# Second layer: another order of spill fetches, x loads and y stores in the sync engine's queue

## The edit

Nothing but the order of calls in the sync engine's program changes. The number and size of transfers, their waits and their buffers stay. Load 3 goes behind fetches 2 and 3; fetches 4 and 5 go ahead of store 2 and load 4; fetch 7 goes ahead of store 3; load 6 goes ahead of fetch 8; load 7 goes ahead of fetches 10 and 11.

```diff
             store(0)
             load_again(2)
             store(1)
-            load_again(3)
             fetch(2)
             fetch(3)
+            load_again(3)
+            fetch(4)
+            fetch(5)
             store(2)
             load_again(4)
-            fetch(4)
-            fetch(5)
             fetch(6)
+            fetch(7)
             store(3)
             load_again(5)
-            fetch(7)
+            load_again(6)
             fetch(8)
-            load_again(6)
             store(4)
             fetch(9)
+            load_again(7)
             fetch(10)
             fetch(11)
-            load_again(7)
             store(5)
             store(6)
             store_last(GROUPS - 1)
```

## The program it belongs to

```python
def _L0_cond_ref(x, h0, Wx, Wh, b):
    xW = jnp.einsum('ntd,dh->nth', x, Wx) + b
    def step(prev_h, xw_t):
        next_h = jnp.tanh(xw_t + prev_h @ Wh)
        return (next_h, next_h)
    _, hs = jax.lax.scan(step, h0, jnp.swapaxes(xW, 0, 1))
    return jnp.swapaxes(hs, 0, 1)

def quant_linear(x, w, b):            # quantise x, w and b, then multiply
    xq, s_in = quant_act_uint8(x)     # one scale from the maximum of all of x
    wq, s_w = quant_weight_int8_perchannel(w)
    bq = quant_bias_int32(b, s_in, s_w)
    return jnp.einsum('btd,fd->btf', xq, wq) + bq

def _L0_ffn_ref(x, w1, b1, w2, b2):   # D = 512, F = 2048
    h = jax.nn.relu(quant_linear(x, w1, b1))
    return quant_linear(h, w2, b2)

x = x + _L0_ffn_ref(_L0_cond_ref(x, cond_1024, ...), ...)
```

## The kernel as it stood

| what | value |
| --- | --- |
| median of 3 runs | 471.6 us (470.42 to 471.89) |
| the profiled execution's own time | 470.56 us |
| its span | 468.4 us |
| TensorE matmul (PE) busy | 461.2 us, 98% of the span |
| VectorE (DVE) busy | 338.7 us, 72% |
| ScalarE (ACT) busy | 257.2 us, 55% |
| GpSimd (POOL) busy | 97.5 us, 21% |
| one fetch | 1,024 KB, median 10.8 us from issue to landing |
| bytes moved from 390.5 to 402.9 us | 221 GB/s, DMA engines busy 65% |
| bytes moved from 402.9 to 415.0 us | 293 GB/s, DMA engines busy 88% |
| bytes moved from 415.0 to 427.5 us | 380 GB/s, DMA engines busy 99% |

### Profiler output for the unedited kernel

One profiled execution on the slowest core, in us unless ns is written; L12 is line 12 of the kernel. 1 busy time (PEld: TensorE's weight loads), 2 busy tenths in 40 slices (PEclk: granted clock), 3 DMA queues, 4 the chain that ended last, 5 costly groups with the idle time before them and its releaser, 6 DMA issues. The chain is left out here.

```text
span 468.4 us, 9119 instructions
## 1 busy us (share of the span) xinstructions
PE 461.2 (98%) x3334; PEld 356.6 (76%) x3334; DVE 338.7 (72%) x568; ACT 257.2 (55%) x476; POOL 97.5 (21%) x69
## 2 busy tenths in 40 slices
PE   8999999999999999999999999999999999999997
PEld 3588888888999999999976444444444478888886
DVE  2789974566455445545777799999768989887985
ACT  0325554554233333323379788888885999924440
POOL 2823372120000000000000000000000565664660
PEclk9999999999999999999999999999999999999999
DMA  8983632020247300000000077740000494889982
GB/s 288 387 318 109 220 123 90 8 84 0 46 101 150 63 1 0 0 0 1 1 1 1 3 291 315 292 180 1 0 0 19 163 324 161 311 306 410 403 334 90
DMA packets 38462, 65.51 MB, mean 140 GB/s; under 512 B 19088, under 2 KB 19744, under 8 KB 34848
## 3 DMA queue, kind: packets, MB, share of 16 engines
q1 hardware_dynamic: 37760, 64.04, 39.0%
q10 hardware_dynamic: 576, 1.05, 0.7%
q0 software_dynamic: 96, 0.01, 0.0%
HBM read 39.93 MB, written 20.97 MB: 130 GB/s over the span
## 5 line engine op out<-in xcount | busy, mean ns | idle before, releaser
L727 POOL TENSOR_SCALAR arena<-arena,bq 128x512 f32<-128x512 f32 x32 | 56.6, 1785 | 302.9 <-DVEq L2076 270.6
L788 PE MATMUL bank<-arena 128*128 (+1 forms) x1024 | 115.1, 275 | 0.0
L788 PEld LDWEIGHTS bank<-arena 128*128 128x128 f32 x1024 | 114.7, 192 | 0.5 <-issue 0.4
L961 PE MATMUL bank<-arena,w_words 128*128 128x512 f16 (+1 forms) x512 | 112.9, 379 | 0.1
L1369 ACT ACTIVATE arena<-bank,bq,s_bits 128x512 f32<-128x512 f32 (+1 forms) x129 | 89.9, 757 | 20.7 <-PE bank L961 14.0
L961 PEld LDWEIGHTS bank<-arena,w_words 128*128 128x128 f16 x512 | 49.3, 98 | 57.5 <-ACT arena L1369 0.3
L1953 DVE TENSOR_REDUCE hid_parts<-arena 128x1 f32<-128x1024 f32 x60 | 70.0, 1212 | 9.3 <-ACT arena L1369 9.1
L1514 ACT ACTIVATE arena<-arena,s_hid_inv 128x1024 uint16<-128x1024 f32 x56 | 59.6, 1139 | 22.4 <-DMA arena<-spill 22.4
L751 PE MATMUL bank<-arena,w_words 128*128 128x256 f32 x224 | 53.3, 382 | 0.0
L2059 DVE SCALAR_TENSOR_TENSOR arena<-bank,s_bits,arena 128x256 f32<-128x256 f32 x98 | 42.8, 476 | 13.3 <-PE bank L1155 8.7
L1337 ACT ACTIVATE arena<-bank 128x128 f32 (+1 forms) x80 | 21.9, 277 | 47.0 <-DVE bank L1668 46.9
(11 more groups left out here) (118 smaller groups left out, 399.3 us busy)
## 6 DMA issues: line engine op xcount, KB each, us to landing
spill<-arena SPq DMA_DIRECT2D x12, 1024.0 KB, 3.9
arena<-spill SPq DMA_DIRECT2D x12, 1024.0 KB, 10.8
arena<-w SPq DMA_DIRECT2D x8, 1024.0 KB, 5.3
arena<-x_t SPq DMA_DIRECT2D x32, 256.0 KB, 3.9
y_t<-arena SPq DMA_DIRECT2D x30, 256.0 KB, 7.3
arena<-x_t SPq DMA_DIRECT2D x7, 1024.0 KB, 9.5
arena<-x_t ACTq DMA_DIRECT2D x4, 256.0 KB, 5.6
arena<-wx SPq DMA_DIRECT2D x4, 256.0 KB, 5.2
```

The source lines that it names most:

```text
L727: nc.gpsimd.tensor_scalar(xb(n)[:, d], xb(n)[:, d], bq2[:, d:d + 1], None, ALU.add).then_inc(xb_ready, 1)
L788: mm = nc.tensor.matmul(bank[:, at + j, 0:COLS], wh_sb[:, k, j * P:(j + 1) * P], state(k), start=(k == 0), stop=(k == KT - 1))
L961: return nc.tensor.matmul(bank[:, at, :], w1t[:, k, f * P:(f + 1) * P], states_in, start=(k == 0), stop=(k == KT - 1))
```

## On the chip

About level: a run takes 0.48% more time than it did.

The changed kernel took 473.73 us (median of 7 runs, 472.31 to 474.83) against 470.87 us for the kernel before (469.74 to 472.33); the ratio is 1.0048, 95% interval [1.0029, 1.0067]. By the ratio it is about 2.3 us slower (the medians differ by 2.86 us). Counted by the ratio, 470.87 x 1.0048 = 473.1 us, it is inside the predicted range of 470.5 to 473.4 us, near its top; the median itself lies 0.3 us above the range. It is on the side given a chance of 0.18.

The account below looks back on a forecast made before the run. TensorE was taken as the limit; 1.0 us of waits in place of 0.82 us, with no loss after turn 5, gave a forecast of 471.9 us, no measurable change, range 470.5 to 473.4 us.

Parts of the forecast that it names:

- the side given a chance of 0.18: Whole kernel: the outcome of being slower by over 0.3%, given a chance of 0.18.
- TensorE is the limit; 0.82 us can be given back at most.: Second layer from 378.6 us on: TensorE waits once, 0.82 us in turn 5, the most the change can recover.
- These delays don't add up: a wait in turn 3 moves all later deadlines too, so the largest counts.: Turns 3 to 5: only the largest load delay counts, taken as 1.0 us of wait in place of 0.82 us.
- Load 3 some 4 to 5 us later: a wait of 0.3 to 1.3 us in turn 3.: Turn 3: two fetches ahead delay load 3 by 4 to 5 us against 3.7 us slack; wait 0.3 to 1.3 us.
- Load 4 by 2 to 3 us: up to 1 us late.: Turn 4: fetches 4 and 5 ahead of store 2 delay load 4 by 2 to 3 us, up to 1 us late.
- Load 5 gains the idle time used earlier, but has fetch 7 in front of it: between 1 us too late and in time.: Turn 5: earlier use of idle time helps load 5, fetch 7 delays it; from 1 us too late to in time.
- No loss after turn 5.: After turn 5: no loss, as loads 6 and 7 come earlier.

## Looking back

### Why the prediction was right about the path and too low in its sizes

**What made the kernel slower.** A load brings x of one turn (512 tokens of the second layer), and TensorE goes on in that turn 3.78 us after GpSimd has begun on it. The new order puts fetches, which TensorE was not waiting for, ahead of loads of x that are needed at once. As far as these traces show, the sync engine's transfers are served nearly in the order of issue, at 290 to 414 GB/s in the stretch of the changed kernel in which the DMA engines are full. In the profiled runs GpSimd began on x of turn 3 at 26.5 instead of 20.6 us, and of turn 5 at 51.6 instead of 49.7 us, after the first quarter product. TensorE, which has work all the rest of the time, then waited 2.18 us in turn 3 and 0.62 us in turn 5, against 0.82 us in turn 5 before: 1.98 us more. From its first to its last quarter products the second layer took 2.04 us more. The measured ratio of 1.0048, about 2.3 us, has one thing more in it, the clock (below).

**The parts.** With only load 3 moved behind fetches 2 and 3, TensorE waited 1.35 us in turn 3 (ratio 1.0038). With all but that part it waited not in turn 3 but 2.15 us in turn 4, and the ratio was 1.0080. Fetches 4 and 5 alone made a wait of 2.44 us in turn 4 (1.0063), the last part alone (fetch 7 ahead of store 3, loads 6 and 7 ahead of later fetches) 5.40 us in turn 5 (1.0107). Every trace in which load 3 stood behind the two fetches has the wait in turn 3 (1.35, 1.97, 2.04 and 2.18 us), and none of the other four has it. So the move of load 3 makes the wait of turn 3, but undoing it gains nothing: load 4 is then 2.4 us late instead of 1.2 us, with no wait ahead to hide it. That this was even slower than the whole change, with 2.15 us of waits against 2.80 us, is the clock: the 64 matmuls behind the wait took 1.66 us longer.

**"TensorE is the limit; 0.82 us can be given back at most."** Right. TensorE had one wait of 0.82 us in this stage, and none of the seven changed orders had a shorter median than the kernel before.

**"These delays don't add up: a wait in turn 3 moves all later deadlines too, so the largest counts."** Half right. The latest starts of GpSimd on turns 3, 4 and 5 that cause no wait are 24.3, 36.5 and 48.9 us after the first quarter product. The parts alone made waits of 1.35, 2.44 and 5.40 us, and together 2.80 us, so they don't add up. A wait does move the later deadlines: with the last part put back load 3 was 2.0 us late and load 4 1.1 us, and the one wait was 1.97 us, in turn 3; with load 3 put back load 5 was 3.6 us late and caused no wait, since the wait of turn 4 and the slow group behind it had already put TensorE off by 3.81 us. But the largest of the parts does not give the whole either (5.40 us alone, 2.80 us together), and a wait moves more than deadlines. Store 3 waits for the results of turn 3, and load 5 is issued behind store 3: in the changed kernel store 3 left at 38.2 instead of 35.9 us, as much later as TensorE had waited in turn 3. The sync engine, held at load 4, came to it no sooner there; but with fetches 4 and 5 put back it stood ready 4.7 us earlier, and store 3 still left at 38.0 us. So the lateness of load 5, 51.6 - 48.9 = 2.7 us, holds the 2.18 us of turn 3 already, and its own wait of 0.62 us came on top. That 2.7 us agrees with the 2.80 us of all waits is no test of the rule: a load that TensorE waits for is late by the sum of all that TensorE has lost up to there.

**"Load 3 some 4 to 5 us later: a wait of 0.3 to 1.3 us in turn 3."** This term was too small, and it is the one that failed most. Load 3 came 6.0 us later, 2.2 us beyond its slack of 3.7 us, and the wait was 2.18 us. Two fetches of 2.1 MB had been counted at 380 GB/s, 5.5 us, less the idle time of the DMA engines; but the first 4 us behind load 3's issue moved only 290 GB/s, and the two issues took the sync engine 0.9 us by themselves. The Trainium skill (DMA: Bandwidth & Descriptors, "Two DMAs through the same engine are not ordered") says that within one queue of one DMA engine descriptors start in order. The trace agrees as far as it goes, since it shows no single descriptors: 4.0 us from issue to use became 9.0 us with two fetches in front.

**"Load 4 by 2 to 3 us: up to 1 us late."** Nearly right: 3.1 us later and 1.2 us late, hidden behind the wait of turn 3.

**"Load 5 gains the idle time used earlier, but has fetch 7 in front of it: between 1 us too late and in time."** Too low as a lateness, 2.7 us, though the two effects that it names did nearly cancel. From the issue of load 5 to its use 10.0 us passed instead of 10.9 us; with fetch 7 and the rest of the last part put back it was 6.4 us. What the term left out is that load 5 was issued 2.8 us later, 2.2 us of it with store 3 in front of it, which had to wait for turn 3. With the last part put back load 5 came at 49.5 instead of 51.6 us, its wait vanished, and the ratio was 1.0013 [0.9989, 1.0037].

**"No loss after turn 5."** Right: TensorE has no wait behind that of turn 5 in any of the traces.

**The sum.** The prediction had 1.0 us of waits in place of 0.82 us, and the trace has 2.80 us. (0.18 us on 471.6 us is 471.8 us; the forecast of 471.9 us has 0.1 us more than its terms.) That 473.1 us lies inside the range is in part luck: the range allowed 1.8 us above the 471.6 us from which the forecast started, and the change cost about 2.3 us, but the kernel before came out 0.7 us lower, at 470.87 us, in the seven runs.

**What the prediction left out.** After a wait of about 2 us TensorE's granted clock may fall. Of the seven runs of the changed kernel three show a mean granted clock of 0.996 and took 473.73 to 474.08 us; the other four show 0.999 or 1.0, and apart from the profiled one (474.83 us, of which 2.3 us are a late beginning ahead of the change) took 472.31 to 472.76 us. The difference is 1.0 to 1.8 us, and none of the 26 runs of the kernel before that were taken beside the experiments had a clock below 0.999. The trace of the changed kernel is of a run without the fall, and its groups behind the 2.18 us wait took 7.15 us as before. That the three slower runs lost their time there is read from other kernels' traces, not from their own: with only load 3 put back, the clock was at 0.50 behind the wait, and 64 matmuls took 8.81 instead of 7.15 us.

### What to carry to other kernels

Where an engine has work all the time, look up for each input the latest start that causes no wait, and don't put a bulk fetch whose user has microseconds to spare ahead of a transfer with little slack. (That ordering by slack would beat the kernel before is not shown: no order tried here did.) Several late inputs are not worth the sum of their waits: undoing the move that makes the visible wait can gain nothing, since the next late input takes its place. A wait puts off more than the deadlines behind it: where a load is issued behind a store of results, the wait reaches the load through that store, and the load can be late again. A store that a load must wait for belongs to that load's path, so what is queued ahead of the store delays the load too.

### What was not expected of the hardware

A stop of TensorE of about 2 us was enough to bring its granted clock to 0.50 (1.2 GHz) for some 3 us, but not each time. With load 3 put back in the changed kernel, a wait of 2.15 us was followed by a row of 64 matmuls that took 8.81 instead of 7.15 us; with the last part put back, a wait of 1.97 us had the same sequel. Waits of 2.18 us in the changed kernel and of 2.04 us with fetches 4 and 5 put back had not. In none of the four had TensorE waited earlier in this stage. The mean granted clock was 0.996 or less in 10 of the 12 runs with load 3 put back, with fetches 4 and 5 alone and with the last part alone, and in 11 of the 31 runs of the other four changed orders. The Trainium skill (TensorE: Matmul & The Clock Gate, "Part 1: The HAM clock gate") says that the clock falls to its lower level of 1.2 GHz after idling. The traces agree on the level, and show that waits of nearly the same length can go either way. In these traces the lower clock made a short wait cost up to 1.66 us more than its own length.

One fetch of 1 MB ahead of load 5, with the later loads also moved, put it off by 4.5 us in one trace, where 1 MB at the 380 to 410 GB/s of that stretch is about 2.6 us. Load 5 was issued 0.9 us later there, which leaves 3.5 us; undoing the same moves in the changed kernel took 3.6 us off the time from issue to use. What makes it more than 2.6 us was not tried apart.
